# A decoder layer on eight cores: another order of all steps, and one semaphore split in two

## The diff under test

All slots of START are replaced by others; no step is added or taken away, and none changes its engine. The semaphore d_ready, on which both halves of `subtract_max` counted together, becomes one for each half, so the scaled exponential of a half waits for its own half alone and not for a count; the others wait for both. Cut to the steps that bear on the stages above (the rest of START changes in the same manner):

```diff
--- before.py
+++ after.py
 START = {
 ...
-    "normalise_x": [6, 21, 22, 74],
+    "normalise_x": [6, 20, 37, 78],
 ...
-    "add_value_bias": [48],
+    "add_value_bias": [12],
 ...
-    "row_max0": [23, 39, 70, 110],
+    "row_max0": [22, 41, 71, 109],
 ...
-    "subtract_max0": [6, 9, 78, 32],
+    "subtract_max0": [4, 9, 76, 34],
 ...
-    "row_max1": [24, 41, 71, 111],
+    "row_max1": [24, 43, 73, 110],
 ...
-    "differences": [27, 37, 16, 31],
+    "differences": [29, 49, 17, 33],
 ...
-    "subtract_max1": [26, 10, 76, 34],
+    "subtract_max1": [28, 10, 75, 35],
 ...
-    "row_z": [29, 51, 80, 131],
+    "row_z": [31, 53, 83, 132],
 ...
-    "row_sed": [33, 57, 93, 134],
+    "row_sed": [34, 58, 89, 135],
 ...
-    "log_x": [0, 5, 10, 45],
+    "log_x": [0, 7, 11, 12],
 ...
-    "context_hi": [8, 18, 33, 77],
+    "context_hi": [9, 18, 50, 69],
 ...
-    "evacuate_scores0": [14, 25, 49, 70],
+    "evacuate_scores0": [13, 29, 47, 71],
 ...
-    "exp_plain": [19, 36, 54, 87],
+    "exp_plain": [21, 36, 52, 92],
 ...
-    "exp_scaled0": [23, 34, 55, 83],
+    "exp_scaled0": [19, 34, 54, 84],
 ...
-    "exp_scaled1": [24, 35, 56, 91],
+    "exp_scaled1": [22, 37, 55, 89],
 ...
-    "evacuate_aT": [37, 53, 74, 121],
+    "evacuate_aT": [38, 51, 73, 120],
 ...
-    "project_bv": [27],
+    "project_bv": [10],
 ...
-    "expert_gate1": [167, 211, 250, 254],
+    "expert_gate1": [168, 211, 250, 262],
 ...
-    "expert_out0": [181, 237, 261, 265],
+    "expert_out0": [180, 237, 260, 265],
 ...
-    "expert_out1": [185, 240, 262, 266],
+    "expert_out1": [185, 240, 263, 266],
 ...
-    "context_rest": [1, 5, 17, 37],
+    "context_rest": [3, 6, 16, 26],
 ...
-    "context_lo": [2, 12, 22, 45],
+    "context_lo": [5, 11, 24, 40],
 ...
-    "entropy_terms": [7, 13, 18, 41],
+    "entropy_terms": [7, 14, 18, 42],
 ...
-    "add_out_bias": [11, 14, 24, 42],
+    "add_out_bias": [1, 2, 20, 43],
 ...
-    "store_k": [0, 5, 14, 30],
+    "store_k": [1, 7, 13, 30],
 ...
-    "load_zeros": [1, 2, 3, 6, 12, 18],
+    "load_zeros": [0, 2, 3, 4, 18, 21],
 ...
 }
@@ -385,7 +385,8 @@
         qk_done, v_done, qk_ready, v_ready = sm("qk_done"), sm("v_done"), sm("qk_ready"), sm("v_ready")
         kn_done, kn_read = sm("kn_done"), sm("kn_read")
         s_half, s_done, s_ready, max_ready, sum_done = sm("s_half"), sm("s_done"), sm("s_ready"), sm("max_ready"), sm("sum_done")
-        dif_ready, d_ready, e1_ready, e2_ready, ed_ready = sm("dif_ready"), sm("d_ready"), sm("e1_ready"), sm("e2_ready"), sm("ed_ready")
+        d_ready = [sm("d_ready0"), sm("d_ready1")]
+        dif_ready, e1_ready, e2_ready, ed_ready = sm("dif_ready"), sm("e1_ready"), sm("e2_ready"), sm("ed_ready")
         abs_done, z_ready, rz_ready, sed_done = sm("abs_done"), sm("z_ready"), sm("rz_ready"), sm("sed_done")
         logs_ready, early_ready, w_arg, w_ready = sm("logs_ready"), sm("early_ready"), sm("w_arg"), sm("w_ready")
         pT_done, pT_ready, o_done, att_ready = sm("pT_done"), sm("pT_ready"), sm("o_done"), sm("att_ready")
@@ -908,7 +909,8 @@
             def evacuate_scores(u, hf):
                 if u >= 1 and hf == 0:
                     act.wait_ge(dif_ready, u)
-                    act.wait_ge(d_ready, 2 * u)
+                    act.wait_ge(d_ready[0], u)
+                    act.wait_ge(d_ready[1], u)
                     act.wait_ge(sum_done, u)
                 act.wait_ge(s_done, 2 * u + hf + 1)
                 nc.scalar.activation(s_sb[:, 8 * hf:8 * hf + 8, :].rearrange("p h k -> p (h k)"),
@@ -917,7 +919,7 @@
             def exp_scaled(u, hf):
                 if u >= 1 and hf == 0:
                     act.wait_ge(pT_done, 2 * u)
-                act.wait_ge(d_ready, 2 * u + hf + 1)
+                act.wait_ge(d_ready[hf], u + 1)
                 nc.scalar.activation(e2[:, 4 * hf:4 * hf + 4, :].rearrange("p n k -> p (n k)"),
                                      dd[:, u % 2, 8 * hf:8 * hf + 8, :].rearrange("p h k -> p (h k)"), ACT.Exp,
                                      scale=coef[:, 4:5]).then_inc(e2_ready, 1)
@@ -926,7 +928,8 @@
                 if u >= 1:
                     act.wait_ge(ed_ready, u)
                     act.wait_ge(z_ready, u)
-                act.wait_ge(d_ready, 2 * u + 2)
+                act.wait_ge(d_ready[0], u + 1)
+                act.wait_ge(d_ready[1], u + 1)
                 nc.scalar.activation(e1[:], dd[:, u % 2], ACT.Exp).then_inc(e1_ready, 1)
 
             def evacuate_probs(u, hf):
@@ -1153,7 +1156,7 @@
                 pool.wait_ge(s_ready, 2 * u + hf + 1)
                 pool.wait_ge(max_ready, 2 * u + hf + 1)
                 tt(dd[:, u % 2, hs, :], s_sb[:, hs, :], rows[:, u, MX, hs].unsqueeze(2).to_broadcast([P, 8, S]),
-                   ALU.subtract).then_inc(d_ready, 1)
+                   ALU.subtract).then_inc(d_ready[hf], 1)
 
             def differences(u):
                 if u >= 1:
@@ -1163,7 +1166,8 @@
 
             def entropy_terms(u):
                 pool.wait_ge(e1_ready, u + 1)
-                pool.wait_ge(d_ready, 2 * u + 2)
+                pool.wait_ge(d_ready[0], u + 1)
+                pool.wait_ge(d_ready[1], u + 1)
                 pool.wait_ge(abs_done, u + 1)
                 tt(ed[:], e1[:], dd[:, u % 2], ALU.mult).then_inc(ed_ready, 1)
 
@@ -1443,7 +1447,7 @@
                 hs = slice(8 * hf, 8 * hf + 8)
                 dve.wait_ge(max_ready, 2 * u + hf + 1)
                 nc.vector.tensor_tensor(dd[:, u % 2, hs, :], s_sb[:, hs, :],
-                                        rows[:, u, MX, hs].unsqueeze(2).to_broadcast([P, 8, S]), ALU.subtract).then_inc(d_ready, 1)
+                                        rows[:, u, MX, hs].unsqueeze(2).to_broadcast([P, 8, S]), ALU.subtract).then_inc(d_ready[hf], 1)
 
             def differences(u):
                 if u >= 1:
@@ -1453,7 +1457,8 @@
 
             def entropy_terms(u):
                 dve.wait_ge(e1_ready, u + 1)
-                dve.wait_ge(d_ready, 2 * u + 2)
+                dve.wait_ge(d_ready[0], u + 1)
+                dve.wait_ge(d_ready[1], u + 1)
                 dve.wait_ge(abs_done, u + 1)
                 nc.vector.tensor_tensor(ed[:], e1[:], dd[:, u % 2], ALU.mult).then_inc(ed_ready, 1)
 
```

More of the change, by code:

```diff
@@ L63 @@
     "gate_exp": [3],
[L64 to L68, removed]
-    "normalise_x": [6, 21, 22, 74],
-    "setup": [7],
-    "spread_bv": [15],
-    "add_value_bias": [48],
-    "read_norms": [25, 45, 79, 128],
-    "row_max0": [23, 39, 70, 110],
-    "subtract_max0": [6, 9, 78, 32],
-    "row_max1": [24, 41, 71, 111],
-    "differences": [27, 37, 16, 31],
-    "subtract_max1": [26, 10, 76, 34],
@@ L79 @@
-    "row_abs": [28, 43, 77, 127],
-    "row_sum": [30, 50, 73, 119],
-    "row_rz": [32, 55, 83, 141],
-    "row_z": [29, 51, 80, 131],
-    "row_sed": [33, 57, 93, 134],
[L84 to L92, removed]
@@ L93 @@
-    "queries": [61, 20, 36, 172],
-    "identity16": [11],
+    "stats_x": [1, 8, 13, 14],
+    "variance_x": [2, 11, 15, 16],
+    "minus_x": [3, 17, 21, 23],
+    "newton_x": [4, 18, 25, 26],
+    "root_x": [5, 19, 35, 45],
+    "normalise_x": [6, 20, 37, 78],
+    "setup": [7],
+    "spread_bv": [9],
+    "add_value_bias": [12],
+    "read_norms": [27, 52, 81, 131],
+    "row_max0": [22, 41, 71, 109],
+    "subtract_max0": [4, 9, 76, 34],
+    "row_max1": [24, 43, 73, 110],
+    "differences": [29, 49, 17, 33],
@@ new lines @@
+    "subtract_max1": [28, 10, 75, 35],
+    "row_abs": [30, 51, 77, 115],
+    "row_sum": [32, 47, 74, 119],
+    "row_rz": [33, 57, 92, 134],
+    "row_z": [31, 53, 83, 132],
+    "row_sed": [34, 58, 89, 135],
+    "weighted_den": [44, 68, 102, 148],
+    "inverse_sum": [46, 69, 103, 150],
+    "head_scale": [48, 70, 105, 151],
+    "attended": [50, 72, 106, 152],
+    "stats_x1": [55, 80, 114, 164],
+    "variance_x1": [56, 82, 116, 166],
+    "minus_x1": [60, None, None, 168],
+    "newton_x1": [62, None, None, 170],
@@ L95 @@
+    "root_x1": [65, None, None, 171],
+    "queries": [67, 19, 37, 172],
+    "identity16": [10],
     "cross_max": [
[4 rows of a table removed]
-    ],
[L101 to L122, removed]
@@ L123 @@
-    "centre_x2": [46, 199, 234, 242],
-    "residual3": [200, 233, 272, 273],
-    "log_x": [0, 5, 10, 45],
[L126 to L129, removed]
-    "context_hi": [8, 18, 33, 77],
-    "values": [12, 29, 44, 89],
-    "context_mid": [13, 30, 52, 106],
-    "order_weights": [4],
-    "evacuate_scores0": [14, 25, 49, 70],
-    "evacuate_scores1": [15, 26, 50, 71],
-    "exp_plain": [19, 36, 54, 87],
@@ L137 @@
-    "exp_scaled0": [23, 34, 55, 83],
-    "exp_scaled1": [24, 35, 56, 91],
[L139 to L143, removed]
-    "evacuate_aT": [37, 53, 74, 121],
[L145 to L150, removed]
[4 rows of a table added]
+    ],
@@ new lines @@
+    "den_error": [153, None, 227, 237],
+    "den_inverse": [154, None, 228, 238],
+    "retrieved": [156, None, 229, 240],
+    "residual2": [158, 52, 230, 242],
```

(137 more changed lines are left out.)

## The computation

```python
x = x + attn(layernorm(x), ...)
x = x + xattn(layernorm(x), ctx, ctx, gamma)
x = x + ffn(layernorm(x), router_w, w1, w2, w3)

# attn
scores = einsum('bhqd,bhkd->bhqk', q, k) / sqrt(hd)
logp = log_softmax(scores)
entropy = -sum(exp(logp) * logp, axis=-1)
...
mean_score = scores.mean(axis=-1)
justice_adjustment = sigmoid(justice_gate) * ((mean_score - scores) * 0.1)
smoothness = -abs(scores[..., 1:] - scores[..., :-1]).mean(axis=-1)
...
attn = softmax(scores - truth_penalty + balance_adjustment + order_bonus + justice_adjustment + harmony_smooth)
out = einsum('bhqk,bhkd->bhqd', attn, v) @ Wo.T + bo
# xattn: sm = softmax(qk * scale); ret = gamma * einsum('bhql,bhdl->bhdq', sm, vh)
# ffn: gate = silu(x @ w1[e]); value = x @ w2[e]; expert_out = (gate * value) @ w3[e]; top 2 experts per token
```

## The kernel as it stood

| | before |
|---|---|
| median of 3 runs, us | 172.93 (171.94 to 173.67) |
| profiled execution, us | 173.38 |
| its span on the slowest core, us | 171.6 (cores: 167.6 to 171.6) |
| TensorE (PE) busy | 148.1 us, 86% |
| VectorE (DVE) busy | 114.5 us, 67% |
| ScalarE (ACT) busy | 109.0 us, 64% |
| GpSimd (POOL) busy | 62.9 us, 37% |
| largest group | DVE L1582, cross maxima: 64 of 681 ns, 41.3 us |
| chain that ended last | PE 58%, ACT 10%, DMA 10%, POOL 7%, DVE 6% |

### Profiler output for the unedited kernel

One profiled execution on the slowest core, in us unless ns is written; L12 is line 12 of the kernel. 1 busy time (PEld: TensorE's weight loads), 2 busy tenths in 40 slices (PEclk: granted clock), 3 DMA queues, 4 the chain that ended last, 5 costly groups with the idle time before them and its releaser, 6 DMA issues.

```text
span 171.6 us, 3505 instructions; the slowest of 8 cores (167.6 to 171.6 us)
## 1 busy us (share of the span) xinstructions
PE 148.1 (86%) x1212; PEld 94.6 (55%) x1212; DVE 114.5 (67%) x308; ACT 109.0 (64%) x252; POOL 62.9 (37%) x107
## 2 busy tenths in 40 slices
PE   0698939779386797989999999999999999899991
PEld 0375726667253665556466555866555755444880
DVE  5538788686979898999999785378743064526200
ACT  3268399587165558899977696746977853684120
POOL 8105672580529938677313114632042000012000
PEclk9999996978969999999999999999999999999999
DMA  6999999582395127622242625100101110000001
GB/s 151 251 294 316 352 195 112 132 191 56 113 170 107 46 55 198 162 71 60 93 116 81 155 64 139 51 0 0 37 31 50 44 34 4 0 0 0 0 31 34
DMA packets 11325, 17.14 MB, mean 100 GB/s; under 512 B 1979, under 2 KB 8523, under 8 KB 10635
## 3 DMA queue, kind: packets, MB, share of 16 engines
q1 hardware_dynamic: 11019, 16.83, 38.2%
q10 hardware_dynamic: 288, 0.08, 0.2%
HBM read 11.49 MB, written 2.88 MB: 84 GB/s over the span
## 4 chain that ended last, share of the span: by engine, by line
PE 58%; ACT 10%; DMA 10%; POOL 7%; DVE 6%; issue 6%; SPq 1%; POOLq 0%; ACTq 0%; DVEq 0%
DMA k_parts<-c_part 8%; PE L L756 8%; PE T L666 7%; PE O L680 7%; PE L L726 6%; PE L L736 6%; PE S L640 5%; ACT pr L978 2%; PE S L726 2%; PE T L736 2%; PE L L746 2%; PE L L626 2%; DMA x_tiles<-in_x 2%; PE S L528 1%; POOL q_tile L1253 1%
## 5 line engine op out<-in xcount | busy, mean ns | idle before, releaser
L1582 DVE TENSOR_REDUCE mx<-S 128x2 f32<-128x512 f32 x64 | 41.3, 681 | 9.2 <-PE S L640 9.0
L978 ACT ACTIVATE pr<-T 128x512 f32<-128x512 f32 x64 | 35.7, 596 | 11.1 <-PE T L666 10.0
L640 PE MATMUL S<-ks,qs 120*128 120x256 bf16 x128 | 22.6, 274 | 2.7 <-DVE mx L1582 1.8
L666 PE MATMUL T<-qs,ks 123*128 123x256 bf16 x128 | 22.0, 273 | 0.3 <-ACT pr L978 0.3
L640 PEld LDWEIGHTS S<-ks,qs 120*128 120x128 bf16 x128 | 10.0, 98 | 12.6 <-DVE mx L1582 6.6
L1268 POOL TENSOR_TENSOR s_sb<-s_sb,wt 128x512 f32<-128x512 f32 x6 | 6.1, 1039 | 27.2 <-DVE wt L1687 27.2
L680 PE MATMUL O<-pr,vaug 128*32 128x256 f32 x256 | 16.1, 383 | 0.0
L756 PE MATMUL L<-w,e 128*128 128x256 f32 x64 | 15.0, 382 | 0.3 <-ACT e L1041 0.3
L666 PEld LDWEIGHTS T<-qs,ks 123*128 123x128 bf16 x128 | 11.4, 97 | 6.6 <-issue 2.2
L756 PEld LDWEIGHTS L<-w,e 128*128 128x128 f32 x64 | 11.7, 190 | 2.0 <-ACT e L1041 0.5
L1168 POOL TENSOR_TENSOR dif_ed<-e,dd 128x1024 f32<-128x1024 f32 x4 | 9.4, 2358 | 8.1 <-ACT e L930 7.0
(11 more groups left out here) (210 smaller groups left out, 307.2 us busy)
## 6 DMA issues: line engine op xcount, KB each, us to landing
w<-in_w SPq DMA_DIRECT2D x3, 1024.0 KB, 13.7
ks<-k_parts SPq DMA_DIRECT2D x12, 192.0 KB
qs<-q_parts SPq DMA_DIRECT2D x8, 288.0 KB
ks<-y_out SPq DMA_DIRECT2D x6, 192.0 KB, 7.1
qs<-y_out SPq DMA_DIRECT2D x6, 192.0 KB, 9.0
k_parts<-c_part SPq DMA_DIRECT2D x12, 64.0 KB, 3.8
q_parts<-q_part SPq DMA_DIRECT2D x12, 64.0 KB, 2.0
o_scratch<-o_sb SPq DMA_DIRECT2D x6, 128.0 KB, 2.1
```

The costliest lines, as they stand in the source:

```text
L640: last = nc.tensor.matmul(s_bank[h % 2][:, qc * D:(qc + 1) * D], qs[0:MAX_ROW, b % RING, HEADS[h], qc * P:(qc + 1) * P], ks[0:MAX_ROW, b % ...
L666: last = nc.tensor.matmul(t_bank[h % 2][:, lc * D:(lc + 1) * D], ks[0:LAST_ROW, b % RING, HEADS[h], lc * P:(lc + 1) * P], qs[0:LAST_ROW, b ...
L978: nc.scalar.activation(pr[:, h // 4, h % 4, :, :].rearrange("p l q -> p (l q)"), t_bank[h % 2][:], ACT.Exp, scale=SCALE_X).then_inc(exp_do ...
L1582: nc.vector.tensor_reduce(mx[:, b, 2 * HEADS[h]:2 * HEADS[h] + 2], s_bank[h % 2][:].rearrange("p (c l) -> p c l", c=2), AX_X, ALU.max).the ...
```

## On the chip

The edit cost 0.69% of the run time.

| | before | after |
|---|---|---|
| median, us (20 runs each, on one chip) | 172.98 (171.75 to 176.74) | 174.08 (172.87 to 187.66) |
| ratio | | 1.0069 [1.0042, 1.0095] |
| profiled execution, us | 173.38 | 174.51 |
| its span, slowest core (cores), us | 171.6 (167.6 to 171.6) | 172.7 (168.7 to 172.7) |
| TensorE, VectorE, ScalarE, GpSimd busy, us | 148.1, 114.5, 109.0, 62.9 | 149.7, 116.5, 109.0, 63.7 |

The forecast was 170.7 us, in 168.3 to 173.3; the kernel became slower and its time lies above the range.

What follows compares the result with a forecast made beforehand. TensorE was taken to bound from about 86 us, with VectorE closest to full before. VectorE's 1.41 us and about half of 1.72 us gave 2.3: 172.9 - 2.3 = 170.6, rounded to 170.7 us, range 168.3 to 173.3.

Steps and rivals of the forecast that it cites:

- From about 86 us TensorE sets the time: From about 86 us to the end: TensorE bounds, busy for all 30.00 us between 90 and 120, its instruction count unchanged.
- The split semaphore is worth nothing by itself: First subtraction's semaphore split in two: only one more wait in a few places, worth nothing by itself.
- Two holes of the first stage close: ScalarE's waits behind GpSimd's first subtraction and in tile 2's context copy close: at most 4.56 us, 2.3 taken as sure.
- What is brought forward before TensorE is full arrives at the end: Before about 86 us: the new sequence pays by what it brings forward before TensorE is full, counted as 2.3 us.
- The second gate product at the end counts zero: Kernel's end: tile 3's second gate product moves behind tile 2's first expert sum; zero, as another expert product covers the activation.
- The way to the other side: Where VectorE has row work and first cross maxima, one late exponential reopens a 2.77 us hole, leaving 173.4 us.

Runs made afterwards that it cites:

- the query path: The changed kernel with tile 1's variance, logarithm and root and the load of its queries put earlier: 172.75 us, 0.9936 of the kernel before.

## Review

### Why the prediction was wrong

- **From about 86 us TensorE sets the time.** Right. Between 90 and 120 us it is busy for 29.97 of 30.00 us, and from the first transposed scores (T) of sequence 3 to its end it needs 79.15 us, before 79.28.
- **The split semaphore is worth nothing by itself.** The trace says so (the stretches behind its first use take 14.55 and 24.61 us with it alone, 14.61 and 24.49 before); the timing, 1.0048 [1.0006, 1.009] from few runs, leaves a cost of a few tenths of a per cent open.
- **Two holes of the first stage close, 2.3 us of them for sure.** Right, and more than that: of ScalarE's 2.77 us 0.69 are left, VectorE's 1.41 us and the 1.72 us in the context copy are gone, and in the mean of the cores the attention output of tile 0 is written 2.20 us earlier and that of tile 1 3.68 us earlier (46.72 instead of 50.40 us).
- **What is brought forward before TensorE is full arrives at the end.** This is the step that failed, and with it the term of -2.3 us in the sum. Of 3.68 us, 0.76 are left when the first transposed scores of sequence 0, those that the cross exponentials need, start (62.11 instead of 62.87 us); those 2.92 us are gone as well when the old order follows (62.08 us). And from there to the same place of sequence 3 the new order needs 26.70 us where the old needed 24.49, a loss of 2.21 us for which the sum had no term. The forecast looked at the places where the old order was poor and took the new order of everything behind them to be as good as the old.
- **The second gate product at the end counts zero.** Near enough: the 79.15 us against 79.28 include it.
- **The way to the other side: a hole reopens where VectorE has row work and cross maxima, 173.4 us.** A hole did reopen, but another one, and it cost more. Not an exponential was late: TensorE waited 0.7 to 2.0 us for the load of the queries of sequence 2. And the hole was weighed against a gain of 2.3 us, when only 0.76 us had arrived.

**The main cause** that the kernel became slower and not faster is the new order of the steps between about 50 and 90 us. With the new order up to 50 us and the old behind it the kernel took 171.82 us, 0.9926 [0.9893, 0.9958] of the kernel before; with the old order up to 50 us and the new behind it, on the same chip, 175.03 us, 1.0115 [1.0055, 1.0175]; with the old order from 50 to 90 us alone 173.05 us, 0.9936 [0.9896, 0.9976] on its chip, where the kernel before ran slower (174.02 us). The stretch between the two places named above takes 24.3 to 24.6 us in the mean of the cores whenever that part is old, 25.4 to 26.7 us whenever it is new.

About half of the 2.21 us lost there is **a load that comes too late**. The queries of sequence 2 depend on the attention output of tile 1. It is 3.68 us earlier, but they are only 1.35 us earlier (51.92 instead of 53.27): VectorE reads the key norms ahead of the variance, ScalarE's logarithm and root (L839) stand behind a copy of probabilities that waits 1.16 us for TensorE, and GpSimd then waits 1.93 us for the root:

```profile
50.06 0.69 ACT L939 ACTIVATE pT<-L,coef 128x512 f32<-128x512 f32 x1 [1.16 <-PE L L604]
50.64 0.28 ACT L835 ACTIVATE ln<-stats,eps 128x1 f32<-128x1 f32 x1
...
51.50 0.34 POOL L1240 TENSOR_SCALAR ln<-ln 128x1 f32<-128x1 f32 x1 [1.93 <-ACT ln L839]
```

(timelines of ScalarE and GpSimd after). In SyncE's queue the load then stands behind a store of keys and a load of mT and is issued 0.51 us earlier than before (60.43, before 60.94). Directly behind it stand three loads of keys, and it takes 5.59 us to its last landing instead of 4.28, so it lands at 66.02 us, 0.79 later than before. That ends the wait on five of the eight cores. With only the variance, the logarithm, the root and this load put earlier, and the keys' store behind the load, it landed at 62.23 us, the wait was gone, the stretch took 25.59 us, and the kernel 172.75 us: 0.9936 [0.9894, 0.9978] of the kernel before on that chip, where the whole change measures 174.08 us and 1.0069 [1.0042, 1.0095] on its own.

The metric is the slowest core, so 1.11 us of the mean weigh more than that: the three cores whose load took under 4.7 us need 25.6 us for the stretch, the two whose load took 6.87 and 7.17 us need 28.3 and 28.5, and one of these is the slowest core. On both TensorE's granted clock fell to half behind the wait, so that a group of cross sums took 3.33 and 3.47 instead of 1.93 us.

The other half, 1.1 us, is **the rest of the new order** in that stretch: also cores whose load is in time need 25.6 instead of 24.5 us. Between 62 and 77 us TensorE waits there for VectorE's maxima (0.5 to 0.7 us), ScalarE's exponentials (0.4) and GpSimd's splitting of maxima (0.2), where on the kernel with the old order in this part one wait of 0.4 us for the maxima is left on most cores. Which of the moved steps brings that in was not tried one by one.

**The clock** takes a part of the 2.92 us that are gone ahead of the first transposed scores. TensorE stands still for 4.30 us on the way to the attention output of tile 1, and its granted clock is at half from about 41 us on: up to 47.2 us on one core, up to 50 to 53 on six, up to 56.4 on one. From that output to the first transposed scores these cores need 14.06, 15.34 to 15.36 and 17.00 us, so on six cores 1.3 us hang on it. It isn't why the kernel is slower than before, since the kernel with only the first part new needs as long there (15.22 us in the mean, after 15.39) and is faster. With 12 fillers in the idle time the mean clock rose from 0.970 to 0.982 and the kernel stayed at 1.0048 [0.9982, 1.0115], but the half clock only became shorter and came later, so that doesn't settle its price. Where the other 1.6 us go is open.

Left open are the small cost of the semaphore; why the query path on top of the fillers measured 1.0055 [1.0014, 1.0097], though the load landed in time there too, so that the size of its worth in the time is less sure than its own interval; the 1.4 us that the kernel with new, old and new order lost behind 90 us; and whether it was the keys' loads alone that made the queries' load longer, as they were not moved by themselves.

### What to carry to other kernels

A new order of everything is the sum of many small changes, some good and some bad: follow a few results that all cores must reach (here an output of each tile, the first scores of each sequence, the last step that is bound) and see at which of them the lead is lost, then put the old order back in that part alone. Price a hole that closes only as far as the next load that was issued at its old place in the queue. Where the slowest core counts, look at all cores: a load that lands late on three of them costs more than its mean. And do not judge fillers by the mean clock: look where the half-clock stretch went.

### What the hardware showed beside this

**A load took longer where three loads were issued directly behind it.** The load of the queries of sequence 2 is the same in all kernels. From its issue to the last landing seen it took, in the mean of 8 cores, 5.59, 5.11 and 5.15 us in the three kernels that issue three loads of keys directly behind it, and 3.78 to 4.42 us in the seven that don't (4.28 before). Single cores overlap: with the loads behind it 3.76 to 7.17 us, without them 3.58 to 6.46, so it is a tendency, and its cause was not tested alone. On the slowest core after, the first part of the keys landed at 62.25 us, 5.57 us ahead of the last part of the queries, though issued behind them. The Trainium skill, page "DMA: Bandwidth & Descriptors", section "Queues, rings and completion order", says that the DMAs of one issuing engine share one ring on each of the same DMA engines and that a later DMA may finish ahead of an earlier one; the trace agrees in so far as parts of the later loads landed first.

**How long half clock lasts behind one idle time differs from core to core.** TensorE's idle time of 4.30 us is the same in all cores of the kernel after,

```profile
42.77 0.69 PE L621 MATMUL O<-ident,att 128*128 128x128 f32 x2 [4.30 <-DVE att L1544]
```

but the granted clock stayed at half for 6.8 us on one core, 10.2 on six and 17.0 on one. The first transposed scores came 1.3 us earlier and 1.65 us later than on the six. Half clock behind the late load, on two cores, made 3.33 and 3.47 us of cross sums of 1.93.

**Two cores can get a lower clock late in the kernel.** With the fillers and the query path together, two cores were granted 0.81 of the clock from 152 us to the end and needed 81.5 and 81.7 us for a stretch of 79.15.

**A small VectorE operation can take the whole length of a GpSimd one.** Timelines of VectorE and GpSimd after, core 7:

```profile
39.95 0.16 DVE L1529 TENSOR_TENSOR recw<-O,rows 128x16 f32<-128x16 f32 x1
40.15 0.25 DVE L1533 RECIPROCAL recw<-recw 128x16 f32<-128x16 f32 x1
40.43 1.35 DVE L1537 TENSOR_TENSOR recw<-recw,rows 128x16 f32<-128x16 f32 x1
...
39.71 2.04 POOL L1165 TENSOR_TENSOR dif_ed<-s_sb 128x1008 f32<-128x1008 f32 x1
```

The product of 16 columns at L1537 takes 1.35 us, and ends at 41.78 us as GpSimd's differences end at 41.75; the product of the same size at L1529, which has one input in PSUM, takes 0.16. It stands on the way to the attention output of tile 1. The Trainium skill, page "SBUF — State Buffer", section "Who interferes with whom", says that a VectorE instruction with two SBUF inputs and a GpSimd instruction that reads SBUF exclude each other for the whole instruction, and that one with at most one SBUF input doesn't contend; the trace agrees. Over all VectorE operations the time above the median of the same line and shape, summed and in the mean of the cores, went from 1.51 us before to 3.38 us after; how much of that is GpSimd's doing was not separated.
